# Chunked attention on Trainium2: the last group of transposed scores moved into its own chunk, keys' transfers first, keys' means from the projection's bank

## The chip, the cores and the metric

One of the cores of one Trainium2 chip runs the whole program. The metric is the device time of one execution in microseconds, from the median of several executions. A separate execution is recorded by the hardware profiler; all rows below are from it.

Engines: PE is TensorE's matmul (PEld its weight load), DVE is VectorE, ACT is ScalarE, POOL is GpSimd, SP is SyncE, which here issues nearly all transfers.

## The reference

x is 4096 tokens by 256. A layer of mixture-of-experts FFN, chunked attention and the same FFN again, each on a layer norm of x and added to x. The change touches attention alone:

```python
q, k, v = proj(wq, bq), proj(wk, bk), proj(wv, bv)   # 32 chunks of 128 tokens, 16 heads of 16
s_intra = jnp.einsum('bhctd,bhcsd->bhcts', q, k) * scale
a_intra = jax.nn.softmax(s_intra, axis=-1)
intra = jnp.einsum('bhcts,bhcsd->bhctd', a_intra, v)
k_means, v_means = k.mean(axis=3), v.mean(axis=3)     # one mean per chunk and head
s_inter = jnp.einsum('bhctd,bhjd->bhctj', q, k_means) * scale
s_inter = jnp.where(causal[None, None, :, None, :], s_inter, -jnp.inf)
inter = jnp.einsum('bhctj,bhjd->bhctd', jax.nn.softmax(s_inter, axis=-1), v_means)
out = einsum('bse,fe->bsf', intra + inter, wo) + bo
```

## The kernel before

Attention works in 8 blocks (b, `NB`) of 512 tokens, each of 4 chunks (j, `TPB`) of 128; n = 4b + j. Every engine has its own program; they meet in semaphores, and the order on each engine is written out by hand. Values are kept as a high and a low part (fp32r), and a projection is three matmuls per half of the contraction (`split3`).

Around chunk n PE runs in this order (`chunk` on PE): `piece(0)`; the scores groups 2 and 3 of chunk n+2, with the products of group 0 of chunk n between them; the turn of the heads of chunk n-1; the turn of the inter probabilities; then products, the turned scores of chunk n+1 (`scores_turned`, L1794, groups 0 to 3 in one bank `ST`, each waiting for ACT's exponential of the group before), output projection, inter scores; `piece(1)` and `piece(2)`; the turned scores' group 3 of chunk n+1; scores groups 0 and 1 of chunk n+3; products of group 3; `piece(3)`. The scores are made twice: once with the queries in rows, of which DVE takes the row maxima (`maximum`, L1566), and once turned, with the maxima as extra rows of the stack (`shift_turn`, ACT's `shift`, SP's `load_shift`), so that ACT's exponential (`probs`, L1414) needs no further pass.

The pieces are the work for later blocks. In a block's chunk 0 they are the values of block b+1; in chunk 1 the turning of x of block b+2 (`x_turn`, L1730) and the keys' and values' means of block b+1 (`key_means`, `value_means`, with the sums of x that DVE makes in `x_low`, L1509); in chunks 2 and 3 the queries' and keys' projection of block b+2 (`project`). Three turn banks `TB` serve all of these in turn; `take` makes PE wait until the last user of a bank is done, for the keys' projection until DVE has made the low part (`keys_low`, L1535).

DVE in a chunk: two maxima, low part of the heads, parts of the maxima, `piece(0)`, output, `inter_heads`, in chunk 2 the statistics of x of block b+3 (L175, waits for its load) and in chunk 3 its norm, `piece(1)`, `inter(n+1)`, `piece(2)`, two maxima, `heads(n)` (L1603 to L1607). The products of group 0 of the next chunk wait for `heads` (`o_chain`).

Projected queries and keys go to DRAM and come back rearranged by heads: `store_q` (L1242), `store_k` (L1251), `load_q` (L1258), `load_k` (L1269, six transfers of 64 KB for each of four places, each of which waits until all turned scores of the chunk that used the place are made). SP's order in a chunk: the next shift; in chunk 0 the output of the last block, `store_k`, `load_q`, `load_k(b+1, 0)`; then `load_k(b+1, j+1)`; in chunk 0 `load_x(b+3)` (L1232); in chunk 3 `store_q(b+2)`. The wait in `load_k` reads:

```python
at_least(sp, sem["st_mm"], 4 * (TPB * (b - 1) + j + 1))
```

The run-up ahead of chunk 0 projects blocks 0 and 1 and makes the scores of chunks 0 and 1 and half of chunk 2.

Of the kernel before, what the change touches and what calls it, by code (L numbers as in the profile page):

```python
# [15 lines left out]
P = 128  # L16
TOK = 4096
D = 256
# [1124 lines left out]
V_PIECE, MEANS_PIECE, PART_PIECE = (0, 2), (2, 3), (0, 2)  # L1143
# [12 lines left out]
def attention(nc, name, con, x_in, out, w_in, bias_in, row_bias_in, pairs, pair_rows, q_rows, k_rows):  # L1156

    with ExitStack() as ctx:
# [12 lines left out]
        XA = m.sb("x_means_again", [P, DC, P])  # L1171
        KT = m.sb("k_means", [P, DC, NC])
# [26 lines left out]
                 "x_means", "q_mm", "k_mm", "v_mm", "km_mm", "vm_mm", "q_ready", "q_hi", "q_lo", "k_hi", "k_lo",  # L1199
# [16 lines left out]
        def _(sp):  # L1216
# [44 lines left out]
            def load_k(b, j):  # L1261
# [4 lines left out]
                for t in range(TERMS):  # L1266
                    for a in range(2):
# [18 lines left out]
            store_q(0)  # L1286
            store_k(0)
            sp.wait_ge(sem["q_stored"], 16 * 2 * DC)
            for j in range(TPB):
                load_first(j)  # L1290
                load_k(0, j)
            store_q(1)
            for n in range(2):
                load_shift(n)
            for n in range(NC):
                b, j = n // TPB, n % TPB
                if n + 2 < NC:
                    load_shift(n + 2)
                if j == 0:
                    if b:  # L1300
                        sp.wait_ge(sem["y_ready"], TPB * b)
                        sp.dma_start(out_v[:, (b - 1) * TPB:b * TPB, :],
                                     Y[(b - 1) % 2][:]).then_inc(stored[(b - 1) % 2], 16)
                    if b + 1 < NB:
                        store_k(b + 1)
                        load_q(b + 1)
                if b + 1 < NB:
                    if j == 0:
                        load_k(b + 1, 0)
                    if j < TPB - 1:  # L1310
                        load_k(b + 1, j + 1)
                if j == 0 and b + XBUF < NB:
                    load_x(b + XBUF)
                if j == 3 and b + 2 < NB:
                    store_q(b + 2)
            sp.wait_ge(sem["y_ready"], NC)
# [5 lines left out]
        def _(pool):  # L1322
# [47 lines left out]
            pool.memset(XK[:], 0.0).then_inc(sem["clear"], 1)  # L1370
            pool.wait_ge(nm.xn_ready, TPB)
# [11 lines left out]
        def _(act):  # L1383
            nm.root(act, 0, 0)
            act.wait_ge(sem["w_loaded"], 48)
            for k in range(4):
# [51 lines left out]
            def chunk(n):  # L1438
# [12 lines left out]
                piece(0)  # L1451
                if n:
# [11 lines left out]
                if nxt:  # L1464
                    probs(n + 1, r, 3)
# [6 lines left out]

            for c in range(DC):
                x_high(0, c)
            for g in range(DC):
# [3 lines left out]
            nm.root(act, 1, 1)  # L1479
# [539 lines left out]
```

## Time and profile before

| | |
|---|---|
| median of 3 runs | 2138.72 us (2136.32 to 2150.28) |
| the profiled execution | 2133.9 us, span 2131.8 us |
| attention's share of the span | from 831.5 to 1297.4 us |
| busy over the span | PE 1946.4 us (91%), DVE 1416.8 (66%), ACT 775.6 (36%), POOL 443.1 (21%) |
| mean granted clock of TensorE | 0.960 |

The busy time of a matmul is modelled and overlaps with the next one's, so a group's cost on PE is better read from start to start. A wait is idle time of an engine and who ended it. The granted clock is a share of 2.4 GHz; the only other level is 1.2 GHz (0.50).

### The profile page before, as it was taken

What the parts mean: (1) busy time and instruction counts of PE and PEld (TensorE: products, weight loads), DVE (VectorE), ACT (ScalarE), POOL (GpSimd) and SP (SyncE); (2) the same over time, 40 slices, a digit from 0 to 9 for tenths busy, and PEclk for the clock granted to TensorE, in tenths of its full rate; (3) what the DMA queues carried; (4) which work ended last, traced back from release to release, by engine and by line L of the source; (5) the groups of instructions that cost most, each with busy time, mean ns of one, the idle gap of its engine ahead of it and who ended that gap; (6) DMA issues with size and microseconds to landing.
All of it is one profiled execution on the core that took longest, in us unless ns stands there. A gap on an engine that the chain in (4) does not pass through costs nothing. (4 is left out here: it accounts for less than half of the span.)

```text
span 2131.8 us, 36160 instructions
## 1 busy us (share of the span) xinstructions
PE 1946.4 (91%) x12540; PEld 1722.4 (81%) x12540; DVE 1416.8 (66%) x3020; ACT 775.6 (36%) x1354; POOL 443.1 (21%) x352
## 2 busy tenths in 40 slices
PE   5999799999999994799999994899799999999996
PEld 4788688888888883688988984787688888888886
DVE  6775477767677763576777654776367677777773
ACT  6333233333333332244444434533233333333331
POOL 0001132332323232011111110001022323232322
PEclk9999899999999997799999997999899999999998
DMA  6412444443544432434554414522344535444441
GB/s 225 108 24 41 117 111 122 106 124 106 125 109 120 112 81 67 154 111 123 139 129 109 120 41 148 164 30 33 87 120 105 127 102 124 114 116 114 118 113 20
DMA packets 154362, 227.04 MB, mean 107 GB/s; under 512 B 23893, under 2 KB 102293, under 8 KB 154005
## 3 DMA queue, kind: packets, MB, share of 16 engines
q1 hardware_dynamic: 121236, 182.71, 29.6%
q0 software_dynamic: 33024, 43.01, 11.9%
q8 instruction: 60, 0.98, 0.2%
q14 instruction: 42, 0.34, 0.1%
HBM read 170.09 MB, written 63.44 MB: 110 GB/s over the span
## 5 line engine op out<-in xcount | busy, mean ns | idle before, releaser
L117 PEld LDWEIGHTS f_e_o<-f_w_part,f_e_h_part 128*128 128x128 f32 x3072 | 406.1, 190 | 29.9 <-DVE f_e_h_part L386 9.0
L117 PE MATMUL f_e_o<-f_w_part,f_e_h_part 128*128 128x256 f32 x3072 | 414.6, 285 | 7.7 <-DVE f_e_h_part L386 7.7
L117 PE MATMUL f_e_g<-f_xth,f_w_part 128*128 128x512 f32 x1024 | 372.5, 405 | 21.5 <-PEq L143 21.5
L363 ACT ACTIVATE f_e_gelu<-f_e_g 128x512 f32<-128x512 f32 x256 | 154.0, 601 | 615.4 <-PE f_e_g L117 615.4
L117 PE MATMUL f_e_u<-f_xth,f_w_part 128*128 128x512 f32 x1024 | 361.8, 394 | 0.0
L370 DVE TENSOR_TENSOR f_e_h<-f_e_gelu,f_e_u 128x512 f32<-128x512 f32 x256 | 175.5, 686 | 260.7 <-ACT f_e_gelu L363 169.7
L996 DVE TENSOR_TENSOR f_w_part<-f_w_raw,f_w_part 128x768 fp32r<-128x768 f32 x248 | 236.2, 952 | 71.9 <-ACT f_w_part L955 71.8
L117 PEld LDWEIGHTS f_e_g<-f_xth,f_w_part 128*128 128x128 f32 x1024 | 194.5, 190 | 58.7 <-issue 21.8
L117 PEld LDWEIGHTS f_e_u<-f_xth,f_w_part 128*128 128x128 f32 x1024 | 193.2, 189 | 44.3
L955 ACT ACTIVATE f_w_part<-f_w_raw 128x768 fp32r<-128x768 f32 x248 | 209.4, 844 | 28.0 <-DMA f_w_raw<-in_expert_w 27.7
L117 PE MATMUL f_e_g<-f_xtl,f_w_part 128*128 128x512 f32 x512 | 203.6, 398 | 0.0
L117 PE MATMUL f_e_u<-f_xtl,f_w_part 128*128 128x512 f32 x512 | 200.5, 392 | 0.0
L386 DVE TENSOR_TENSOR f_e_h_part<-f_e_h,f_e_h_part 128x512 fp32r<-128x512 f32 x256 | 177.3, 693 | 8.8
L916 POOL DMA_INDIRECT f_gathered<-table,f_index x120 | 123.4, 1029 | 265.0 <-DVE f_index L328 236.6
L926 POOL DMA_INDIRECT x_after_ffn<-f_e_out,f_index x60 | 105.8, 1763 | 279.1 <-ACT f_e_out L968 247.2
L926 POOL DMA_INDIRECT out<-f_e_out,f_index x60 | 106.2, 1770 | 276.9 <-ACT f_e_out L968 263.2
L1835 PE MATMUL at_heads_ps<-at_v,at_probs_t 128*128 128x102 f32 (+5 forms) x1024 | 136.1, 277 | 10.9 <-DVE at_heads L1605 10.1
L1835 PEld LDWEIGHTS at_heads_ps<-at_v,at_probs_t 128*128 128x128 f32 x1024 | 129.3, 197 | 15.3 <-issue 13.9
L377 DVE CAST f_e_h_part<-f_e_h 128x512 fp32r<-128x512 f32 x256 | 112.9, 441 | 8.8
L117 PEld LDWEIGHTS f_s_o<-f_w_part,f_s_h_part 128*128 128x128 f32 x768 | 100.6, 192 | 20.2 <-DVE f_s_h_part L386 9.1
L1414 ACT ACTIVATE at_probs_t<-at_scores_t 128x512 f32<-128x512 f32 x128 | 76.5, 597 | 111.0 <-PE at_scores_t L1794 111.0
L117 PEld LDWEIGHTS f_e_u<-f_xtl,f_w_part 128*128 128x128 f32 x512 | 96.7, 189 | 21.1
(228 smaller groups left out, 2952.3 us busy)
## 6 DMA issues: line engine op xcount, KB each, us to landing
f_w_raw<-in_expert_w SPq DMA_DIRECT2D x248, 384.0 KB, 3.1
at_k_stack<-k_rows SPq DMA_DIRECT2D x192, 64.0 KB, 4.0
at_q_stack<-q_rows SPq DMA_DIRECT2D x21, 512.0 KB, 8.0
table<-f_p_xn SPq DMA_DIRECT2D x16, 512.0 KB, 4.7
q_rows<-at_q_part SPq DMA_DIRECT2D x32, 256.0 KB, 2.5
k_rows<-at_k_part SPq DMA_DIRECT2D x32, 256.0 KB, 3.1
f_p_x<-in_x SPq DMA_DIRECT2D x8, 512.0 KB, 7.3
x_after_ffn<-f_s_y POOLq DMA_DIRECT2D x8, 512.0 KB, 6.1
```

The source lines that it names most:

```text
L117: ins = pe.matmul(out, lhs[a], rhs[b], start=first and n == 0, stop=last and n == 2, skip_group_check=True)
L363: self.nc.scalar.activation(self.GEL[u % 2][:], self.GP[u % 2][:], ACT.Gelu).then_inc(self.gelu_done, 1)
L370: dve.tensor_tensor(self.HF[u % 2][:], self.GEL[u % 2][:], self.UP[u % 2][:], ALU.mult).then_inc(self.hf_ready, 1)
L377: ins = engine.tensor_copy(self.HP[u % 2][0][:], self.HF[u % 2][:])
L386: engine.tensor_tensor(self.HP[u % 2][1][:], self.HF[u % 2][:], self.HP[u % 2][0][:].bitcast(F32), ALU.subtract).then_inc(self.ready, 1)
L916: pool.indirect_dma_start(XG[q][:, t, :], None, table, bass.IndirectOffsetOnAxis(IDX[q][:, t:t + 1], 0)).then_inc(gathered[q], 16)
L926: pool.indirect_dma_start(acc, bass.IndirectOffsetOnAxis(IDX[q][:, t:t + 1], 0), EO[q][:, t, :], None, compute_op=ALU.add).then_inc(scatte ...
L955: nc.scalar.activation(W[0][:, place(u), :], WR[:, u % RAW, :], ACT.Copy).then_inc(w_hi, 1)
L996: dve.tensor_tensor(W[1][:, place(u), :], WR[:, u % RAW, :], W[0][:, place(u), :].bitcast(F32), ALU.subtract).then_inc(w_lo, 1)
L1414: nc.scalar.activation(PT[r][i][:], ST[:], ACT.Exp, scale=SCALE).then_inc(sem["exp_ready"], 1)
L1835: ins = pe.matmul(OB[:, h * (HD + 1):e * (HD + 1)], PT[j % 2][i][:, q * P:(q + 1) * P], V[s][:, j, h:e, :].rearrange("p h d -> p (h d)"), ...
```

## The change

PE makes group 3 of the turned scores of chunk n inside chunk n, behind `piece(0)` and scores group 2, and scores group 3 moves ahead of the products of group 0; ACT's exponential of the group moves likewise. The small matmuls of the keys' means go; DVE reduces each bank of the keys' projection (`key_sums`), scales the sums and adds the bias, and the bank is free with the sum. SP stores and loads the keys at the head of a block's chunk 0, ahead of the next shift; the queries' load moves into chunk 3 of the block before, the x load from chunk 0 into chunk 1, the output behind both. The run-up is put in another order on all engines; part of the first keys' load is issued by ACT, and the first stores go out part by part (`store_first`). The diff, cut:

```diff
-V_PIECE, MEANS_PIECE, PART_PIECE = (0, 2), (2, 3), (0, 2)
+V_PIECE, MEANS_PIECE, PART_PIECE = (0, 2), 3, (0, 2)
...
-            def load_k(b, j):
+            def load_k(b, j, halves=(0, 1)):
...
                         r = HD * a
                         sp.dma_start(KB[2 * HD * t + r:2 * HD * t + r + HD, j, :, a, :].bitcast(F32),
...
+                for g in range(DC):
+                    for k, ready in enumerate((high, low)):
+                        sp.wait_ge(sem[ready], g + 1)
+                        sp.dma_start(rows[k, g * P:(g + 1) * P, :], parts[k][:, g, :].bitcast(F32)).then_inc(sem[stored_], 16)
+
+            store_first(QP, q_rows, "q_hi", "q_lo", "q_stored")
+            store_first(KP, k_rows, "k_hi", "k_lo", "k_stored")
             sp.wait_ge(sem["q_stored"], 16 * 2 * DC)
-            for j in range(TPB):
+            load_first(0)
+            load_k(0, 0, (0,))
+            for j in range(1, TPB):
+                if j == TPB - 1:
+                    load_shift(0)
                 load_first(j)
                 load_k(0, j)
             store_q(1)
-            for n in range(2):
-                load_shift(n)
+            store_k(1)
+            load_shift(1)
+            load_q(1)
             for n in range(NC):
                 b, j = n // TPB, n % TPB
+                if j == 0 and b + 1 < NB:
+                    if b:
+                        store_k(b + 1)
+                    load_k(b + 1, 0)
                 if n + 2 < NC:
                     load_shift(n + 2)
-                if j == 0:
-                    if b:
-                        sp.wait_ge(sem["y_ready"], TPB * b)
-                        sp.dma_start(out_v[:, (b - 1) * TPB:b * TPB, :],
-                                     Y[(b - 1) % 2][:]).then_inc(stored[(b - 1) % 2], 16)
-                    if b + 1 < NB:
-                        store_k(b + 1)
-                        load_q(b + 1)
-                if b + 1 < NB:
-                    if j == 0:
-                        load_k(b + 1, 0)
-                    if j < TPB - 1:
-                        load_k(b + 1, j + 1)
-                if j == 0 and b + XBUF < NB:
+                if j < TPB - 1 and b + 1 < NB:
+                    load_k(b + 1, j + 1)
+                if j == 0 and b:
+                    sp.wait_ge(sem["y_ready"], TPB * b)
+                    sp.dma_start(out_v[:, (b - 1) * TPB:b * TPB, :],
+                                 Y[(b - 1) % 2][:]).then_inc(stored[(b - 1) % 2], 16)
+                if j == 1 and b + XBUF < NB:
                     load_x(b + XBUF)
                 if j == 3 and b + 2 < NB:
                     store_q(b + 2)
+                    load_q(b + 2)
...
                 piece(0)
+                probs(n, n % 2, 3)
                 if n:
                     heads_high(n - 1)
                 inter_turned(n)
                     probs(n + 1, r, 2)
                 piece(1)
                 piece(2)
-                if nxt:
-                    probs(n + 1, r, 3)
                 if n == 0:
                     nm.root(act, 2, 0)
...
+            for k in range(2):
+                weights_high(k)
             for c in range(DC):
                 x_high(0, c)
+            for k in range(2, 4):
+                weights_high(k)
...
             nm.root(act, 1, 1)
+            act.wait_ge(sem["k_stored"], 16 * 2 * DC)
+            act.wait_ge(sem["k_zeroed"], 1)
+            for t in range(TERMS):
+                act.dma_start(KB[2 * HD * t + HD:2 * HD * (t + 1), 0, :, 1, :].bitcast(F32),
+                              k_parts[K_KIND[t]][:, HD:2 * HD, 0:P].rearrange("p r x -> r p x")).then_inc(k_loaded[0], 16)
             for c in range(DC):
                 x_high(1, c)
             for g in range(DC):
                 queries(1, 1, g, TB[2 - g])
-            for g in range(DC):
-                keys_high(1, g, TB[g])
+            keys_high(1, 0, TB[0])
             shift(0)
+            keys_high(1, 1, TB[2])
+            probs(0, 0, 0)
             shift(1)
-            for i in range(4):
+            for i in range(1, 3):
                 probs(0, 0, i)
...
-            def key_means(b):
-                dve.wait_ge(sem["km_mm"], b + 1)
-
+            def key_sums(b, g, t=None):
+                t = t or TB[TURN_PIECE[PART_PIECE[g]]]
+                dve.tensor_reduce(KS[:, g, :], t[:].rearrange("p (t k) -> p t k", k=P), AX_X,
+                                  ALU.add).then_inc(sem["k_sums"], 1)
+                dve.wait_ge(sem["k_sums"], DC * b + g + 1)
+                if first(b):
+                    dve.wait_ge(sem["clear"], 2)
                 at_least(dve, sem["km_ready"], DC * b)
-                for g in range(DC):
-                    dve.tensor_scalar(KT[:, g, :], TB[TURN_PIECE[MEANS_PIECE[0]]][:, g * NC:(g + 1) * NC],
-                                      BC[:, 1, g:g + 1], None, ALU.add).then_inc(sem["kt_ready"], 1)
+                dve.tensor_scalar(KT[:, g, b * TPB:(b + 1) * TPB], KS[:, g, :], 1.0 / P, BC[:, 1, g:g + 1], ALU.mult,
+                                  ALU.add).then_inc(sem["kt_ready"], 1)
...
-                        if j == 1 and k in MEANS_PIECE:
-                            (key_means, value_means)[MEANS_PIECE.index(k)](b + 1)
+                        if j == 1 and k == MEANS_PIECE:
+                            value_means(b + 1)
...
                             keys_low(b + 2, PART_PIECE.index(k))
+                            key_sums(b + 2, PART_PIECE.index(k))
...
+            weights_low(2)
             statistics(1)
...
-            x_means(0)
-            for k in range(2, 4):
-                weights_low(k)
             norm(1)
...
             for c in range(DC):
                 x_low(1, c)
-            for g in range(DC):
-                queries_low(1, 1, g)
-            for g in range(DC):
-                keys_low(1, g, TB[g])
-            for n in range(2):
-                for i in range(4):
-                    maximum(n, i)
-                maximum_parts(n)
-            key_means(0)
-            value_means(0)
-            x_means(1)
+            for i in range(2):
+                maximum(0, i)
+            queries_low(1, 1, 0)
+            for i in range(2, 4):
+                maximum(0, i)
+            maximum_parts(0)
+            queries_low(1, 1, 1)
+            keys_low(1, 0, TB[0])
+            key_sums(0, 0, ST)
+            for i in range(2):
+                maximum(1, i)
+            keys_low(1, 1, TB[2])
+            for i in range(2, 4):
+                maximum(1, i)
+            maximum_parts(1)
+            key_sums(0, 1, IB)
+            x_means(0)
             for i in range(2):
                 maximum(2, i)
+            key_sums(1, 0, TB[0])
+            key_sums(1, 1, TB[2])
+            value_means(0)
             inter(0)
+            weights_low(3)
+            x_means(1)
...
-                t_ = bank or take(TURN_PIECE[PART_PIECE[g]], ("q_hi", "k_lo")[k], DC * b + g + 1)
+                t_ = bank or take(TURN_PIECE[PART_PIECE[g]], ("q_hi", "k_sums")[k], DC * b + g + 1)
...
-            def key_means(b):
+            def value_means(b):
                 pe.wait_ge(sem["x_means"], 2 * DC * (b + 1))
-                t_ = take(TURN_PIECE[MEANS_PIECE[0]], "kt_ready", DC * (b + 1))
-                for g in range(DC):
-                    for c in range(DC):
-                        ins = pe.matmul(t_[:, g * NC:(g + 1) * NC], WR[:, 1, c, g * P:(g + 1) * P], XK[:, c, :],
-                                        start=c == 0, stop=c == DC - 1)
-                ins.then_inc(sem["km_mm"], 1)
-
-            def value_means(b):
-                t_ = take(TURN_PIECE[MEANS_PIECE[1]], "vb_ready", b + 1)
+                t_ = take(TURN_PIECE[MEANS_PIECE], "vb_ready", b + 1)
...
                 piece(0)
                 if far:
                     scores(n + 2, b2, j2, b2 % 2, 2)
-                products(n, b, j, s, 0)
+                scores_turned(n, j, s, 3)
                 if far:
                     scores(n + 2, b2, j2, b2 % 2, 3)
+                products(n, b, j, s, 0)
                 if n:
                     heads_turn(n - 1)
                 inter_turn(n)
                         pe.wait_ge(sem["km_ready"], DC * (b1 + 1))
                     inter_scores(n + 1, j1, b1 % 2)
                 piece(2)
-                if nxt:
-                    scores_turned(n + 1, j1, b1 % 2, 3)
...
-            pe.wait_ge(sem["w_lo"], 4)
+            pe.wait_ge(sem["w_lo"], 3)
             values(0, 0, TB[0])
             values(0, 1, OB)
             pending[0] = (sem["v_ready"], TPB // 2)
             for c in range(DC):
                 x_turn(1, c)
-            for g in range(DC):
-                project(1, 0, g, take(2 - g, "q_hi", DC + g + 1))
-            for g in range(DC):
-                project(1, 1, g, take(g, "k_lo", DC + g + 1))
-            for n in range(2):
-                for i in range(4):
-                    scores(n, 0, n, 0, i)
-                shift_turn(n)
-            pe.wait_ge(sem["clear"], 3)
-            key_means(0)
-            value_means(0)
+            for i in range(2):
+                scores(0, 0, 0, 0, i)
+            project(1, 0, 0, take(2, "q_hi", DC + 1))
+            for i in range(2, 4):
+                scores(0, 0, 0, 0, i)
+            project(1, 0, 1, take(1, "q_hi", DC + 2))
+            project(1, 1, 0, take(0, "k_sums", DC + 1))
+            shift_turn(0)
+            for i in range(2):
+                scores(1, 0, 1, 0, i)
+            project(1, 1, 1, take(2, "k_sums", DC + 2))
+            for i in range(2, 4):
+                scores(1, 0, 1, 0, i)
+            pe.wait_ge(sem["k_sums"], 1)
+            pe.wait_ge(sem["pairs_marked"], 16)
+            scores_turned(0, 0, 0, 0)
+            shift_turn(1)
             for i in range(2):
                 scores(2, 0, 2, 0, i)
+            scores_turned(0, 0, 0, 1)
+            value_means(0)
+            scores_turned(0, 0, 0, 2)
             pe.wait_ge(sem["km_ready"], DC)
             inter_scores(0, 0, 0)
-            pe.wait_ge(sem["pairs_marked"], 16)
-            for i in range(4):
-                scores_turned(0, 0, 0, i)
+            pe.wait_ge(sem["w_lo"], 4)
```

## Rows read from the trace of the kernel before

**Rows 1.** Busy time by stretch: us, each engine (instructions), PE clock, DMA, GB/s

```profile
831.50:891.92 60.42, 34.96 (x142) 28.80 (x143) 33.68 (x87) 17.26 (x29) 13.02 (x10) 0.67 0.47 156
...
908.84:1297.42 388.58, 365.41 (x2786) 345.49 (x2786) 261.75 (x663) 161.39 (x306) 52.02 (x65) 0.97 0.40 104
```

**Rows 2.** Waits of PE from 905 to 1290: total us, times, longest

```profile
PE at_heads_ps L1835 <- DVE at_heads L1605: 10.1, 17, 0.9
PE at_scores L1777 <- DMA at_k_stack<-k_rows: 8.4, 5, 2.7
PE at_turn L1730 <- DVE at_v L1544: 4.6, 1, 4.6
```

**Rows 3.** SP in order: start, us; last, keys' loads, ns min/median/max

```profile
1034.38 2.67 SPq L1269 DMA_DIRECT2D at_k_stack<-k_rows  x6
...
1055.24 2.60 SPq L1251 DMA_DIRECT2D k_rows<-at_k_part  x4
...
1060.57 5.62 SPq L1269 DMA_DIRECT2D at_k_stack<-k_rows  x12
...
L1269 SPq DMA_DIRECT2D at_k_stack<-k_rows x192: 302/430/1574, 859.7 to 1243.0; - x192
```

**Rows 4.** Busy time of PE from scores group 0 to group 2

```profile
920.87:924.55 3.68, 3.68 (x25) 1.00 0.33 92
970.12:976.78 6.66, 6.66 (x22) 0.53 0.49 108
1021.90:1025.59 3.69, 3.69 (x23) 1.00 1.15 222
1070.56:1075.88 5.32, 5.32 (x22) 0.68 0.75 165
1122.96:1129.73 6.77, 6.77 (x22) 0.52 0.38 88
```

**Rows 5.** Order of time on PE: the keys' means of one block

```profile
1018.40 0.98 PE L1755 MATMUL at_turn<-at_x_means,at_w_raw 128*128 128x32 f32 x8
```

**Rows 6.** PE in order, around the third and fourth chunk of a block

```profile
1024.01 1.74 PE L117 MATMUL at_turn<-at_xt_part,at_w_part 128*128 128x512 f32 x6
...
1038.06 1.11 PE L1835 MATMUL at_heads_ps<-at_v,at_probs_t 128*128 128x102 f32 x8 [0.71 <-DVE at_heads L1605]
...
1047.78 1.67 PE L117 MATMUL at_turn<-at_w_part,at_xt_part 128*128 128x256 f32 x12
...
1049.64 1.11 PE L1835 MATMUL at_heads_ps<-at_v,at_probs_t 128*128 128x102 f32 x8
```

**Rows 7.** DVE in order, those chunks; last, x sums, ns min/median/max

```profile
1031.39 1.40 DVE L175 BATCH_NORM_STATS2 at_stats<-at_x 128x6 f32<-128x256 f32 x4
...
1046.97 0.75 DVE L1535 SCALAR_TENSOR_TENSOR at_k_part<-at_turn,at_bias_col,at_k_part 128x512 fp32r<-128x512 f32 x1
...
L1509 DVE TENSOR_REDUCE at_x_sum<-at_turn x16: 679/688/692, 843.5 to 1176.6; 128x4 f32<-128x512 f32 x16
```

**Rows 8.** Issues and landings: x of attention (its five), x of the FFN, keys

```profile
DMA to landing us min/median/max: 5.9/8.4/9.8
...
f_p_x<-x_after_attention SPq DMA_DIRECT2D x1, 512.0 KB, 4.3
...
at_k_stack<-k_rows SPq DMA_DIRECT2D x6, 64.0 KB, 2.1
```

**Rows 9.** Order of time in the run-up, PE and ACT

```profile
857.07 2.93 PE L117 MATMUL at_turn<-at_w_part,at_xt_part 128*128 128x256 f32 x12 [3.31 <-DVE at_w_part L1674]
...
861.46 1.04 PE L1730 MATMUL at_turn<-const_ident,at_xn 128*128 128x128 f32 x8
...
891.92 2.79 PE L117 MATMUL at_turn<-at_w_part,at_xt_part 128*128 128x256 f32 x12
...
862.09 1.09 ACT L1390 ACTIVATE at_xt_part<-at_turn 128x512 fp32r<-128x512 f32 x2 [7.52 <-PE at_turn L1730]
```

**Rows 10.** Order of time on ACT in chunk 0

```profile
903.59 1.28 ACT L186 ACT_TABLE_LOAD   x1
```

More of the change, by code:

```diff
@@ L1171, in attention @@
         XA = m.sb("x_means_again", [P, DC, P])
+        KS = m.sb("k_sum", [P, DC, TPB])
         KT = m.sb("k_means", [P, DC, NC])
@@ L1198, in attention @@
         names = ("w_loaded", "w_hi", "w_lo", "clear", "k_zeroed", "pairs_copied", "pairs_marked", "xt_mm", "x_hi", "x_lo", "x_sums",
-                 "x_means", "q_mm", "k_mm", "v_mm", "km_mm", "vm_mm", "q_ready", "q_hi", "q_lo", "k_hi", "k_lo",
+                 "x_means", "q_mm", "k_mm", "v_mm", "vm_mm", "q_ready", "q_hi", "q_lo", "k_hi", "k_lo", "k_sums",
                  "q_stored", "k_stored", "q_loaded", "v_ready", "kt_ready", "km_ready", "vb_ready", "vm_ready",
@@ L1266, in load_k @@
                 for t in range(TERMS):
-                    for a in range(2):
+                    for a in halves:
                         r = HD * a
@@ L1284, in load_first, with store_first @@
                                  ).then_inc(first_loaded[j], 16)
-            store_q(0)
-            store_k(0)
-            sp.wait_ge(sem["q_stored"], 16 * 2 * DC)
-            for j in range(TPB):
+            def store_first(parts, rows, high, low, stored_):
+                for g in range(DC):
[4 more added lines that the diff above has]
+            store_first(KP, k_rows, "k_hi", "k_lo", "k_stored")
+            sp.wait_ge(sem["q_stored"], 16 * 2 * DC)
+            load_first(0)
[3 more added lines that the diff above has]
+                    load_shift(0)
                 load_first(j)
@@ L1370, in _ @@
             pool.memset(XK[:], 0.0).then_inc(sem["clear"], 1)
+            pool.memset(KT[:], 0.0).then_inc(sem["clear"], 1)
             pool.wait_ge(nm.xn_ready, TPB)
@@ L1385, in _, with weights_high @@
             act.wait_ge(sem["w_loaded"], 48)
-            for k in range(4):
+            def weights_high(k):
                 nc.scalar.activation(W[0][:, k], WR[:, k], ACT.Copy).then_inc(sem["w_hi"], 1)
@@ L1540, in values @@
                 if first(b):
-                    dve.wait_ge(sem["clear"], 3)
+                    dve.wait_ge(sem["clear"], 4)
                 dve.wait_ge(sem["v_mm"], 2 * b + v + 1)
@@ L1558, in value_means @@
                 at_least(dve, sem["vm_ready"], 2 * b)
-                dve.tensor_tensor(VB[:], TB[TURN_PIECE[MEANS_PIECE[1]]][:, 0:D], BR[:, 0, :],
+                dve.tensor_tensor(VB[:], TB[TURN_PIECE[MEANS_PIECE]][:, 0:D], BR[:, 0, :],
                                   ALU.add).then_inc(sem["vb_ready"], 1)
@@ L1866, in piece @@
                             values(b + 1, V_PIECE.index(k))
-                        if j == 1 and k in MEANS_PIECE:
-                            (key_means, value_means)[MEANS_PIECE.index(k)](b + 1)
+                        if j == 1 and k == MEANS_PIECE:
+                            value_means(b + 1)
                     if b + 2 < NB:
```

## The prediction, made before the change was run

> **What bounds the kernel now.** The page says that PE is busy for 91% of the span, and its slices put the low stretches at the stage borders. I therefore went first to the busy time by stage. Attention runs from 831.5 to 1297.4. Its run-up to chunk 0 takes 60.4 us with PE busy for 35.0 at a granted clock of 0.67, and the chunks behind the first take 388.6 with PE busy for 365.4 [rows 1]. So PE bounds the chunks, and what can be won is idle time of PE, its work, and its clock. The list of waits for those chunks names three: products held by DVE's heads (17 times, 10.1 us), scores held by the transfer of the keys' stack (5 times, 8.4 us), and one wait of 4.6 us on DVE in the first chunk [rows 2]. The order of time then shows what stands around them.
>
> **The keys' transfers.** SP issues the storing of the keys of a block only behind the output and the next shift, then the queries' load, then the keys' load at 1060.6 [rows 3]; the scores of the next block need it at 1070. Five times PE waits for it. The same stretch of work, scores to scores, takes 3.68 us at granted clock 1.00. Three of the five waits were followed by a fall towards the lower level (1.2 GHz in place of 2.4), and the stretch took 6.66, 5.32 and 6.77; behind another of the five it took 3.69 at 1.00, no fall [rows 4]. Against 3.68 the falls cost 2.98 + 1.64 + 3.09 = 7.7 us. The change stores and loads the keys first. The store starts when the keys' low parts are there, about at the chunk's start (1047.7 [rows 7]) instead of 1055.2. Now the queries' load (1.5 MB) stands ahead of it. At the rate of that queue in the trace, 1 MB stored in 5.3 us (from 1055.24 to 1060.57) and the queries' 1.5 MB at the same pace in 8, both are done some 10 us into the chunk, and the keys land some 16 us in, where 22 are allowed (a block's first chunk starts at 1047.78 [rows 6], and its scores of the next block come in the second chunk, at about 1069.7). The wait goes: **-8.4**, and its falls: **-7.7**. Behind it on SP stands the next shift, which now leaves 12 to 13 us into the chunk and is needed at about 16; margin 1 us, cost between 0 and 1 us in six blocks; I take **+1**.
>
> **Keys' means.** PE loses eight small matmuls in each of seven blocks inside the loop. They are busy for 0.98 us [rows 5], of which the next group overlaps some 0.15. 7 x 0.83 = **-5.8** (bounds 0, where the wait for the keys behind them would have taken it in, and 6.9). In their place DVE reduces both projection banks of each block: 0.688 a piece by the same reduction of the x sums [rows 7], and a small operation behind it that waits for the sum, at some 0.2; 0.9 in all. The first of a chunk's two lies in a gap of DVE ahead of the inter heads. The second is on the path: the bank is freed by the sum, no longer by the low part. Today the low part ends at 1047.7 and PE takes the bank at 1047.78 without delay [rows 6, 7]. Then it is free at 1048.4, and the values (1.5), scores (0.3), turned scores (0.5) and scores (0.3) end at 1051.0; today the same pieces with the turned group earlier end at 1049.64 + 0.3. So it costs 1.0, in six blocks: **+6.0** (bounds 0, were all of it under other work, and 6 x 1.8 = 11, both reductions open).
>
> **The last turned group.** It is moved, not removed: one group (0.5 us) leaves the end of a chunk and comes back ahead of the first products of the next. In chunks in which PE waits there for DVE's heads it fills nothing new, since DVE's chain from the inter scores over two maxima to the heads has its length in any case. What is won is the fourth scores group, which now runs inside the wait that ends at 1038.06 [rows 6] and not after it: about 0.3 us. 17 waits of 0.59 on average [rows 2]: 17 x 0.3 = **-5.1** (bounds 0 and 10.1).
>
> **What waits for the moved group.** The loads of the keys' part 1 to 3 wait for all four turned groups of the chunk that used that place, and the fourth now runs in the next chunk. SP stands at this wait, and behind it stands the load of a new x block, which the change also puts from a block's first chunk into its second. Take the block at 1024. The third chunk starts there (0.5 us earlier without the turned group), project 1.6, scores 0.25, turned group 0.5: 1025.9. Six keys' loads take 2.67 us to issue [rows 3]: the x load leaves at 1028.6. DVE wants it at 1031.39 for its statistics [rows 7]. How long does it take? The five in attention landed after 5.9 to 9.8 us behind a full queue; in the last FFN's preparation the same 512 KB landed after 4.3, and keys' loads in a quiet queue after 2.1 [rows 8]. Here the queue is quiet, so I take 4.3: landing at 1032.9, DVE stands 1.5 us. From the statistics to the heads DVE has hardly a gap, and PE waits for it at 1038.06 already [rows 6], so all of it reaches PE. What lands within 2.8 us costs nothing. Five blocks: **+7.5** (bounds 5 x 1.2 and 5 x 5.6 = 28 by the median landing of 8.4). The gap of PE grows to about 2 us, and after five waits on the keys three falls were seen, at 2.6 us each; with some work inside the gap I take 1 us each: **+5** (0 to 13).
>
> **The run-up.** Today PE turns the second block at 861.46 and starts chunk 0 at 891.92 [rows 9]. With the third weights' low part made earlier PE's values follow the projections without their wait of 3 us, and the second block is turned at about 857.4, 4 us sooner. ACT now waits for the keys' store (some 858) and issues three loads ahead of its x copies; the trace has no transfer issued by ACT, so its price is bounded by the shortest and longest issue of SP for such a load, 0.30 and 1.57 us each [rows 3]; I take 0.5, near the median of 0.43, and the copies start at 859.3 instead of 862.1. From there DVE has some 20 us of work nearly without gaps (ten maxima, four key sums of 0.9, low parts, means), and PE's value means wait for the third key sum. That puts chunk 0 at 883.2: 8.7 sooner, less the turned group that moved into chunk 0 (1.1 at the low clock): **-7.6** (0 to -14).
> ACT's three loads run beside SP's three. The Trainium skill, "DMA: Bandwidth & Descriptors", section "Issuing engines are not separate DMA queues", says that issuing from a second engine saves only the sequencer's time, usually small against the transfer. Here six issues take 2.67 us and such a load lands in 2.1 [rows 3, 8], so the saving is not small; were it, the run-up would give 6.3 in place of 7.6.
> In chunk 0 ACT's root for the third block no longer stands behind the last turned group's exponential: its table load starts at 903.59 right behind it [rows 10]; the third one ends about 2.2 us sooner, and now the load starts there. DVE's norm and PE's 4.6 us wait behind it shrink by that: **-2.2**.
>
> **The sum.** Gains 8.4 + 7.7 + 5.8 + 5.1 + 7.6 + 2.2 = 36.8; losses 1 + 6 + 7.5 + 5 = 19.5; net -17.3 us. The profiled execution took 2133.9 (span 2131.8), the median of the runs is 4.8 above it at 2138.7; taken off the median: 2121.
>
> **The rivals.**
> - The late x load stays below what the clock minds, and the key sums hide in part: 1 us each of stall, no falls, 3 for the sums. For it: the stall is broken by three short groups. Against: three of the five waits on the keys, with 8.4 us in all, were followed by falls. 2121 - 2.5 - 5 - 3 = 2111. Chance 0.28.
> - The other side: the x load lands as late as it did in attention so far, 8.4 us. Stall 5.6 x 5 = 28, with falls of 13: gains 36.8 against 48, 2150. It decides from a landing of 7.8 us on: the gains less the other losses, 36.8 - 12, are 24.8, or 5.0 for each of five, on top of the 2.8 that cost nothing. Against: those five stood behind a queue at its limit. Chance 0.10.
> - The run-up gives nothing, since DVE, which gets four more reductions there, is as late with chunk 0 as PE was: 2129. Chance 0.12.
> - The change doesn't do what it says of the keys: the queries' 1.5 MB, now ahead, holds their store and the 16.1 us of waits and falls stay: 2137. Against: 6 us of margin. Chance 0.08.
> - My forecast, 2121, own range 2112 to 2130: 0.42.
>
> **How the numbers follow.** Under the first rival and the forecast's lower edge lie the low cases; 2103 adds the run-up's far bound, and 2140 takes in all but the late landing: that leaves out about 2 in 10. About 1% is what a measurement of this kernel can tell from no change: 2117.3 and 2160.1. Below lies nearly all of the first rival (0.27) and a third of the forecast (0.15): 0.42. Above only a part of the other side with more of the same: 0.05. Within: 0.53.
>
> **What the profile after would show.** The wait of scores on the keys' stack gone, and no stretch at 0.5 behind it; statistics of DVE waiting for the x transfer in each third chunk, five times, 1 to 2 us (this is the step I am least sure of); values of PE waiting for the key sum in each block's first chunk; the products' wait for heads smaller by 0.3 a time; chunk 0 starting some 52 us after attention's start in place of 60.4. The prediction is wrong if the x load's landing is far from 4.3 us, if the next shift arrives after its turned scores, or if falls of the clock come at other places.

## The result, and the profile after

The changed kernel took 2122.59 us (median of 4, 2121.29 to 2126.61) beside 2139.09 for the kernel before: ratio 0.9919, 95% interval 0.9891 to 0.9947. 0.0081 of 2138.6 is 17.3 us. The profiled execution took 2121.3 (span 2119.2).

The busy time of the changed kernel by stretch: first attention's run-up to chunk 0, then chunk 0 to the last store, then the part behind chunk 0, from PE's first turning of x in chunk 1 on, as in the second of [rows 1] (us, each engine with its instructions, PE clock, DMA share, GB/s):

```profile
831.81:887.06 55.25, 29.68 (x130) 24.13 (x131) 36.59 (x90) 17.46 (x29) 13.26 (x11) 0.69 0.77 200
887.06:1288.92 401.86, 373.37 (x2822) 352.86 (x2822) 275.30 (x707) 167.71 (x317) 54.87 (x67) 0.96 0.36 103
...
903.11:1288.92 385.81, 360.60 (x2734) 340.46 (x2734) 266.17 (x673) 161.53 (x307) 53.93 (x65) 0.97 0.36 103
```

Against [rows 1] the run-up is 5.2 us shorter (60.4 to 55.25) and the part behind chunk 0 only 2.8 (388.6 to 385.8). Attention as a whole, from SP's first issue to that of its last store, went from 465.9 us to 457.1: 8.8. The other 3.8 us of the 12.6 us between the two spans (2131.8 and 2119.2) lie in the two FFNs, whose code is the same. Over all fourteen profiles of this study what lies outside attention varied from 1660.0 to 1667.1 (before: 1665.9, after: 1662.1), with no pattern by version. So the comparisons below go by the ratio of medians, and by the length of attention in the profile, not by spans.

What PE waited for from 905 to 1290 in the changed kernel (total us, times, longest):

```profile
PE at_scores L1803 <- DVE at_minus_max L1590: 6.4, 9, 1.1
PE at_scores_t L1820 <- DMA at_q_stack<-at_minus_max_t: 6.3, 3, 3.0
PE at_turn L117 <- DVE at_k_sum L1571: 5.3, 6, 0.9
PE at_heads_ps L1861 <- DVE at_heads L1629: 1.9, 2, 0.9
```

Beside [rows 2]: the 8.4 us on the keys' stack are gone. Heads fell from 10.1 to 1.9, but scores now wait for DVE's maxima, and the key sums' 5.3 are new. So are 6.3 us on the transfer of a shift, the largest surprise. SP in order shows why:

```profile
1043.55 1.31 SPq L1259 DMA_DIRECT2D at_q_stack<-q_rows  x3
1045.04 2.14 SPq L1252 DMA_DIRECT2D k_rows<-at_k_part  x4
1056.72 2.70 SPq L1270 DMA_DIRECT2D at_k_stack<-k_rows  x6
1059.52 0.64 SPq L1278 DMA_DIRECT2D at_q_stack<-at_minus_max_t  x1
```

The store at 1045.04 stands behind the queries' 1.5 MB (such stores landed after 8.6 us at the median, after 3.1 in the kernel before), and SP stands at the wait for it until 1056.72. The shift, whose data were ready at 1051, stands behind both. PE and its clock answer so (order of time on PE at two of the three places, then the windows behind them):

```profile
1007.91 1.09 PE L1820 MATMUL at_scores_t<-at_q_stack,at_k_stack 100*128 100x128 f32 x4 [3.01 <-DMA at_q_stack<-at_minus_max_t]
...
1062.10 0.78 PE L1820 MATMUL at_scores_t<-at_q_stack,at_k_stack 100*128 100x128 f32 x4 [1.99 <-DMA at_q_stack<-at_minus_max_t]
```

```profile
1008.00:1018.00 10.00, 10.00 (x48) 9.95 (x48) 2.73 (x6) 2.65 (x5) 0.00 (x0) 0.50 0.26 82
1062.00:1067.00 5.00, 4.90 (x29) 4.88 (x30) 1.11 (x3) 1.46 (x3) 0.00 (x0) 0.66 0.53 169
1085.00:1090.00 5.00, 4.88 (x30) 4.70 (x29) 3.85 (x11) 1.95 (x5) 0.00 (x0) 0.66 0.22 58
```

Ten microseconds at the lower level (0.50, 1.2 GHz) follow the 3.01 us wait, some three and a half the one of 1.99; behind the third wait on a shift, of 1.34 us, the clock stayed at 1.00. The fall at 1085 follows a stall of DVE on the late x load and, behind it, 1.06 us of PE's wait for the maxima. DVE stood 1.64 us for x on average (DVE's waits, then the landings of these five x loads, min/median/max):

```profile
DVE at_stats L175 <- DMA at_x<-x_after_ffn: 8.2, 5, 1.9
```

```profile
DMA to landing us min/median/max: 4.2/4.4/4.7
```

### The profile page after: what moved, and what is told of

The parts are those of the page before. It is cut to its first block and busy times, and to the rows that moved or that the text cites. A ratio compares the mean times of both kernels' runs of the same rounds, so it can differ in the third digit from the quotient of the medians.

```text
span 2119.2 us, 36060 instructions
## 1 busy us (share of the span) xinstructions
PE 1936.9 (91%) x12476; PEld 1713.3 (81%) x12476; DVE 1424.8 (67%) x3036; ACT 775.1 (37%) x1354; POOL 443.5 (21%) x353
```

## The experiments

Each version was timed beside the kernel before. "Attention" is its length in the profiled execution. The kernel before had medians of 2138.56, 2135.29 and 2137.66 us in the three sets of runs, so ratios are compared; 0.001 is 2.1 us. The intervals reach about 0.002 to 0.003 either way, so a difference between two versions is uncertain by some 7 us. Where a smaller one is given below, the ratio alone doesn't show it, and what speaks for it are the waits in the two profiles. Attention's length comes from one execution each. The expectations count from medians, 2122.6 for the changed kernel and 2106.6 for the run both; the text goes by ratios.

| version | median us | ratio, 95% | attention us |
|---|---|---|---|
| before | 2138.6 | 1 | 465.9 |
| changed kernel | 2122.59 | 0.9919 (0.9891 to 0.9947) | 457.1 |
| x_front | 2117.39 | 0.9900 (0.9877 to 0.9923) | 449.5 |
| shift_between | 2112.04 | 0.9869 (0.9844 to 0.9894) | 443.0 |
| old_group3 | 2123.15 | 0.9927 (0.9903 to 0.9951) | 455.8 |
| keys_first | 2135.93 | 0.9987 (0.9965 to 1.0009) | 474.4 |
| both | 2106.58 | 0.9856 (0.9835 to 0.9877) | 439.2 |
| keys_shift | 2118.95 | 0.9924 (0.9905 to 0.9944) | 449.6 |
| scores_behind | 2131.98 | 0.9977 (0.9958 to 0.9996) | 470.6 |
| old_means | 2139.22 | 1.0024 (0.9998 to 1.0050) | 469.7 |
| both_old_group3 | 2102.21 | 0.9831 (0.9809 to 0.9853) | 438.7 |
| both_scores_behind | 2108.23 | 0.9860 (0.9838 to 0.9882) | 447.0 |
| both_old_means | 2108.33 | 0.9858 (0.9835 to 0.9882) | 439.1 |
| both_late_wait | 2100.30 | 0.9826 (0.9804 to 0.9849) | 434.8 |

The theory: the keys' transfers are worth the 16 us that the prediction gave them, and the shift, now behind them on SP, takes most of it back. The rival: falls of the clock come whatever the transfers do, and the gain has other sources.

### The shift out of the keys' way: shift_between

```diff
                     if b:
                         store_k(b + 1)
-                    load_k(b + 1, 0)
                 if n + 2 < NC:
                     load_shift(n + 2)
+                if j == 0 and b + 1 < NB:
+                    load_k(b + 1, 0)
```

> The changed kernel with one edit: in a block's first chunk the next shift is loaded between the storing of the keys and the loading of their part 0, in the 11 us in which SP waits for the store. Theory (the shift stands on SP behind the keys' load, 3 waits of turned scores with 6.3 us in all, two of them followed by a clock fall): the waits on the shift gone, 6.3 us and 2 to 4 us of falls less, 2112 to 2116. Rival (the keys' load of part 0 is pushed late by the shift's own wait and the wait on the keys' stack comes back): scores wait for the keys' stack again, 2120 to 2126.

SP in order after this edit:

```profile
1034.65 1.82 SPq L1252 DMA_DIRECT2D k_rows<-at_k_part  x4
1040.67 0.64 SPq L1278 DMA_DIRECT2D at_q_stack<-at_minus_max_t  x1
1046.31 5.53 SPq L1270 DMA_DIRECT2D at_k_stack<-k_rows  x12
```

The shift leaves inside the 11.7 us in which SP stands for the store anyway. No wait on a shift and none on the keys' stack is left; attention is 14.1 us shorter, the median ratio 0.0050 lower, 10.7 us. The theory holds; its price is the 6.3 us of waits and the falls behind them.

### The x load: x_front, and both edits together

```diff
+                if j == 0 and b + XBUF < NB:
+                    load_x(b + XBUF)
                 if j == 0 and b:
...
-                if j == 1 and b + XBUF < NB:
-                    load_x(b + XBUF)
```

> The changed kernel with one edit: the load of a new x block goes back from a block's second chunk into its first, behind the keys' part 1. Theory (the late x load stalls DVE's statistics by 1.64 us in each of five blocks and PE with it, and a clock fall follows some of these): statistics' wait of 8.2 us over five gone, PE about 8 us shorter plus 2 to 4 us of falls; 2111 to 2114 against 2122.6 of the changed kernel. Rival (PE waits for DVE's chain there anyway, and the stall is taken in): statistics' wait gone, time 2121 to 2123.

> The changed kernel with both edits: the x load back in a block's first chunk, and the shift loaded between the storing and the loading of the keys. Theory (two separate stalls): their gains of 5.2 and 10.6 us against 2122.6 add up, 2105 to 2109; neither the wait on the shift nor DVE's wait for x is left. Rival (the two share their clock falls, or the x load ahead delays the keys' loads): 2110 to 2114.

DVE's wait for x is gone in both. x_front came out at 2117.4, between its theory (2111 to 2114) and its rival (2121 to 2123). By the ratio x_front gives 4.1 us against the changed kernel; on top of shift_between it gives 2.8. Alone they lower the ratio by 0.0019 and 0.0050, together by 0.0063: nearly additive. What the stall costs PE is read from its waits with the shift out of the way; first shift_between, then both:

```profile
PE at_scores L1804 <- DVE at_minus_max L1591: 6.0, 9, 1.0
```

```profile
PE at_scores L1804 <- DVE at_minus_max L1591: 2.9, 5, 0.8
```

In shift_between DVE still stood 7.7 us in five stalls for x, but PE's waits differ by 3.1 only, and no low clock followed any of the five: it was 1.00 in the ten microseconds behind each. So under half of DVE's stall reached PE.

### The keys' transfers alone: keys_first, keys_shift

The kernel before, with SP's order alone changed. keys_first has the changed kernel's order of keys and shift, keys_shift the shift between the store and the load (the old places of the three calls, not shown, go):

```diff
+                if j == 0 and b + 1 < NB:
+                    store_k(b + 1)
+                    load_k(b + 1, 0)   # keys_shift: behind the next load_shift
                 if n + 2 < NC:
                     load_shift(n + 2)
...
                     store_q(b + 2)
+                    load_q(b + 2)
```

> The kernel before with SP's order alone changed: in a block's first chunk the keys are stored and their part 0 loaded ahead of the shift and the output, and the queries' load goes to the end of the block before. The x load stays in the first chunk. Theory (the keys' wait of 8.4 us and the clock falls behind it, 7.7 us, are most of the change's gain, and the shift behind the keys' load gives some back): 8.4 + 7.7 less 6 for the shift's waits and some falls, net -6 to -12 against the kernel before, 2127 to 2133. Rival (the shift's wait takes the place of the keys' one with its falls): 2136 to 2140.

> The kernel before with the keys first on SP, as in the run keys_first, but with the shift loaded between the storing and the loading of the keys. Theory (the keys' wait of 8.4 us and 7.7 us of clock falls are recoverable, and in keys_first the shift's wait of 7.4 us with falls of its own took their place): no wait on the keys' stack, none on the shift, 2138.6 less 12 to 17 is 2122 to 2127. Rival (falls of the clock come at other places whatever the transfers do): 2130 to 2137.

PE's waits in keys_first (first fence) and in keys_shift (second):

```profile
PE at_heads_ps L1836 <- DVE at_heads L1606: 9.2, 16, 0.9
PE at_scores_t L1795 <- DMA at_q_stack<-at_minus_max_t: 7.4, 4, 2.8
PE at_turn L1731 <- DVE at_v L1545: 4.6, 1, 4.6
```

```profile
PE at_heads_ps L1837 <- DVE at_heads L1607: 10.1, 17, 0.9
PE at_turn L1732 <- DVE at_v L1546: 4.6, 1, 4.6
```

keys_shift has [rows 2] to the digit but for the line of the keys' stack, which is gone. It gives 16.3 us by the ratio and 16.3 in attention's length; the prediction had 8.4 + 7.7 = 16.1. (Its median of 2119 lies under the expected 2122 to 2127 because the kernel before was 3 us lower in that set.) In keys_first the keys' wait is gone as well, and 7.4 us of waits on the shift took its place, with a fall behind the one of 2.78 us and behind the one of 1.92 (granted clock 0.54 from 1065 to 1080), none behind the one of 1.01: 2.8 us are left of the gain by the ratio, and its interval takes in no gain at all: here the rival of its expectation came true. Three lines of SP's order decide whether this half of the change is worth anything.

### The other halves, on the changed kernel and on the repaired one

The turned group back at the end of the chunk before (old_group3), the fourth scores group back behind the first products (scores_behind), and the keys' means of the blocks from the third on by matmuls again (old_means). Of the edits the two short ones of PE's order:

```diff
                 piece(2)
+                if nxt:
+                    scores_turned(n + 1, j1, b1 % 2, 3)   # old_group3
...
-                scores_turned(n, j, s, 3)                 # old_group3
-                if far:
-                    scores(n + 2, b2, j2, b2 % 2, 3)      # scores_behind
                 products(n, b, j, s, 0)
+                if far:
+                    scores(n + 2, b2, j2, b2 % 2, 3)      # scores_behind
```

> The changed kernel with the last turned group (scores and probabilities) put back to the end of the chunk before, in the loop and in the run-up; everything else of the change stays. Theory (with the group inside its own chunk the fourth scores group runs inside the wait for DVE's heads, and the group delays the keys' loads and with them the x load): heads' wait of products back near 10 us, but SP's keys' loads one group earlier so that DVE's stall for x falls from 1.64 to about 1.1 each; net 0 to +5 us against the changed kernel, 2122 to 2128. Rival (the move is worth nothing, since DVE's chain sets those chunks in any case): 2119 to 2122.

> The changed kernel with the fourth scores group put back behind the first products; the turned group stays inside its chunk. Theory (the fourth scores group inside DVE's heads wait gives 0.3 us a chunk): heads' wait of products back to 8 us or more in some 17 places, 3 to 5 us slower than the changed kernel, 2125 to 2128. Rival (the order is neutral, DVE's chain or the maxima set those chunks): 2121 to 2124.

> The changed kernel with the keys' means of the blocks from the third on made by TensorE again, out of the x means, by eight small matmuls in a block's second chunk; no sums of the keys on DVE in the loop. The first two blocks keep the sums. Theory (6 matmul groups cost 0.83 us each, 5.0 in all, and the key sums cost the bank 0.9 us each, 5.3 in all): the wait on the key sum gone, 5 us of PE work back, within 1 us of 2122.6. Rival (the key sum's wait is mostly other idle time moved): 2 to 5 us slower, 2125 to 2128.

old_group3 came out as the changed kernel, within 2 us. Its edit leaves the fourth scores group ahead of the first products, so it takes back the turned group's move alone. Two opposite things moved in it: the waits on the shift rose to 8.4 us, and DVE's wait for x fell from 8.2 us to none (the expectation had 1.1 in each block), though the x load stayed in the second chunk. So it was the turned group's move that made the x load late, as the prediction had said: the keys' loads ahead of it on SP wait for that group.

The other two lost 12.4 and 22.5 us by the ratio (9.4 and 16.6 by the medians), far more than either theory gave. PE's waits on the shift in old_means, then the clock of old_means and of scores_behind:

```profile
PE at_scores_t L1838 <- DMA at_q_stack<-at_minus_max_t: 12.2, 6, 3.6
```

```profile
890.00:1290.00 400.00, 375.52 (x2804) 355.41 (x2804) 262.70 (x682) 165.22 (x311) 54.69 (x66) 0.95 0.36 102
890.00:1290.00 400.00, 373.12 (x2740) 353.66 (x2739) 269.70 (x689) 164.35 (x311) 53.60 (x65) 0.94 0.37 102
```

In old_means the shift's wait doubled (12.2 us in six places), and both spent more time at the lower clock than the changed kernel (0.97 over the same stretch). Not all of it can come from the shift: from 890 to 905, some 60 us ahead of the first late shift, both stood at 0.50 where the changed kernel had 0.84, and both reached the first turning of x in chunk 1 some 4 and 5 us later after attention's start. Why isn't shown. The three were run again with both SP edits in place:

> The version with both SP edits, and the last turned group back at the end of the chunk before (loop and run-up). Theory (the group's move is worth the fourth scores group inside the heads wait, 0.3 us a chunk by the prediction, and 2.2 us in chunk 0): heads' wait of products about 4 us in 12 places as in the run old_group3, the wait on DVE's values of 4.6 us in chunk 0 back; 2 to 6 us slower than 2106.6, 2109 to 2113. Rival (worth nothing, as in the run old_group3, which came out equal to the changed kernel): 2105 to 2108.

> The version with both SP edits, and the fourth scores group put back behind the first products. Theory (0.3 us in each of 17 places, 5.1 in all, and most of the 9.4 us seen in the run scores_behind was clock falls that started from the shift's wait): 2110 to 2113. Rival (the order itself breeds the falls): 2115 to 2118.

> The version with both SP edits, and the keys' means of the blocks from the third on made by TensorE again, no sums in the loop. Theory (5.0 us of matmuls come back, 5.3 us of waiting on the key sums go; the 16.6 us lost in the run old_means came from the shift's wait, 12.2 us instead of 6.3, and its falls): within 2 us of 2106.6. Rival (the matmuls cost PE more than the sums' wait): 2110 to 2118.

PE's waits of both_old_group3, and of both:

```profile
PE at_heads_ps L1863 <- DVE at_heads L1631: 4.0, 12, 0.9
PE at_turn L117 <- DVE at_k_sum L1573: 2.7, 6, 0.4
...
PE at_scores L1805 <- DVE at_minus_max L1592: 1.0, 3, 0.4
```

```profile
PE at_turn L117 <- DVE at_k_sum L1572: 5.3, 6, 0.9
...
PE at_heads_ps L1862 <- DVE at_heads L1630: 1.9, 2, 0.9
```

Now the three differ from the run both by some 5 us at most, so the large losses needed the two late transfers; what links them to the falls stays open. The means are worth 0.4 us by the ratio, that is nothing clear of noise. Without the sums PE waits 1.7 us in six places for the keys' low part, so the sums added 3.6 us of waiting and not 5.3, against the matmuls' 5 by estimate. The turned group's move is worth nothing: 2.1 us less on heads, but 1.9 more on the maxima (2.9 against 1.0) and 2.6 more on the key sums, since the group had covered half of each. Its undoing was expected to cost 2 to 6 us and measured 0.0025 faster, with intervals that overlap, and 0.5 us in attention's length. So no gain of the move is seen. Heads' wait of 10.1 us in keys_shift is 4.0 here: most of its fall belongs to the order of the fourth scores group, which this edit keeps. The order of the fourth scores group is worth 0.9 us by the ratio. The profiled execution of both_scores_behind was the slowest of its six, with heads' wait at 7.4 in 17 places and 7.8 us more attention; how much of that is the order's and how much the clock's stays open. The median lies below the expected 2110 to 2113, but the uncertainty of the difference takes in the predicted 5.1 us.

### The run-up: both_late_wait

```diff
-            pe.wait_ge(sem["w_lo"], 4)
             for n in range(NC):
...
             def output(n):
+                if n == 0:
+                    pe.wait_ge(sem["w_lo"], 4)
```

> The version with both SP edits, and PE's wait for the low part of the fourth weights (2.6 us ahead of chunk 0 in the changed kernel) moved to the first output product that reads it, in chunk 1. Theory (this wait is part of why the run-up gave 4.4 us instead of 7.6): chunk 0 starts 2 to 3 us sooner, 2104 to 2106. Rival (PE stands 2 to 3 us later in chunk 0 for DVE's maxima instead, since DVE is as late as PE): 2106 to 2108.

In the changed kernel PE stood ahead of chunk 0 for a part of the weights that chunk 1 reads first. The order of time there on PE, on DVE and on POOL:

```profile
887.06 2.93 PE L117 MATMUL at_turn<-at_w_part,at_xt_part 128*128 128x256 f32 x12 [2.60 <-DVE at_w_part L1699]
```

```profile
845.67 0.68 DVE L1699 TENSOR_TENSOR at_w_part<-at_w_raw,at_w_part 128x512 fp32r<-128x512 f32 x1
...
885.03 1.98 DVE L1699 TENSOR_TENSOR at_w_part<-at_w_raw,at_w_part 128x512 fp32r<-128x512 f32 x1
```

```profile
884.13 2.33 POOL L1339 TENSOR_TENSOR at_x_plus_bias<-at_x,at_bias_row 128x1024 f32<-128x1024 f32 x1
```

With the wait at its reader, the run-up of both (first row) became that of both_late_wait (second):

```profile
831.85:887.09 55.24, 29.94 (x131) 24.36 (x131) 36.54 (x90) 17.35 (x29) 13.27 (x11) 0.69 0.76 199
```

```profile
829.15:881.07 51.92, 29.06 (x130) 23.79 (x131) 33.99 (x86) 17.33 (x29) 10.42 (x10) 0.70 0.75 201
```

Chunk 0 starts 3.3 us sooner after attention's start, and attention is 4.5 us shorter; the ratio gives 6.4, of which the rest is within its interval. The expectation had 1 to 3 us, as it took 2 to 3 us for the start of chunk 0. (The 4.4 us that it gives the run-up are 5.2 from attention's start to chunk 0.) This is the fastest version: 2100.30 us, ratio 0.9826 to the kernel before, where the changed kernel has 0.9919.

## Why the prediction came out as it did, point by point

The whole was forecast at -17.3 us and came at 17.3 by the ratio (the interval is 11 to 23). Its terms, by ratios times 2138.6:

| term | predicted | measured |
|---|---|---|
| keys' wait and its falls | -16.1 | -16.3 (keys_shift) |
| means, key sums, group, run-up, root | -14.7 | -14.5 (both less keys_shift) |
| the next shift late | +1 | +9.4 (x_front less both) |
| x load late, and its falls | +12.5 | +4.1 (changed kernel less x_front) |

The last two missed, in opposite directions, and their sum of 13.5 is the same. The agreement of the total is owed to that: it is luck, and each measured term is itself uncertain by some 7 us.

- **Keys' transfers**: the mechanism and the size held.
- **The next shift** failed: "the next shift, which now leaves 12 to 13 us into the chunk and is needed at about 16; margin 1 us". Without its wait for the key sum the chunk would have begun at 1043.77. The shift left 15.8 us later (1059.52) and landed 18.3 later, where PE wanted it 16.3 later (1060.1): needed when it was forecast, but late, as the store behind the queries took 11.7 us from issue to the keys' load, where the text had both transfers done some 10 us into the chunk. Its pace was right: 5.3 and 8 us are 13.3, and from the queries' issue at 1043.55 to 1056.72 it took 13.2. What was wrong is when they start. To be done by 10 the queries must leave some 3 us ahead of the chunk; they left at its start, behind the storing of the queries, issued at 1039.37. The landing isn't what was missed: with issue at 12 to 13 and need at 16, a margin of 1 us already holds some 2 to 3 us for it, and it took 2.6. The cost was put at 0 to 1 us a block; the falls of the clock that the text priced behind the keys' waits were not priced here, behind a wait of the same kind.
- **The x load**: landing 4.3 assumed, 4.4 measured; stall 1.5 assumed, 1.64 measured. What failed is "so all of it reaches PE": 3.1 of 7.7 did. And of five stalls one was followed by a fall in the changed kernel and none in shift_between, where the text took 1 us each.
- **Key sums and means**: +6.0 against 5.3 waited, in six places of 0.9; of which 1.7 would be there without the sums. Net with the matmuls 0.2 was predicted, and 0.4 measured the other way, neither clear of zero.
- **The last turned group**: "What is won is the fourth scores group", -5.1. Heads' wait fell by 8.2, 6.1 of it already in both_old_group3, where the turned group stays in its old place, but 5.4 us of waits on the maxima came, 1.9 where x is not late. Undoing the group's move cost nothing (both_old_group3), undoing the scores' order 0.9 us by the ratio (both_scores_behind), with the 5.1 inside its uncertainty. So the wait behaved as forecast, and the time won by it is not shown.
- **The run-up**: chunk 0 was to start 8.7 us sooner before the group's 1.1 was taken off; it started 5.2 sooner, and 8.5 with both_late_wait. The three loads took ACT 1.82 us, where 1.5 was assumed. What the text left out is PE's own wait for the fourth weights, which cost 3.3 us; it had DVE's chain alone set the start.
- **ACT's root**: -2.2 predicted; PE's wait behind DVE's values went from 4.6 to 2.7, -1.9.

The five small terms are shown as a sum only. Singly, the run-up (5.2), the root (1.9), the scores' order (0.9) and the means (0.4) come to 8.4 of the 14.5, with nothing for the group; attention's length puts the sum at 10.4 (keys_shift less both). The 6 us left over are of the size of the intervals of two ratios and stay open.

The rivals: the first, of a late x load that stays harmless (1 us of stall each, no falls), was wrong in the stall and near in the price: 4.1 us against its 5.0. The x load landed early enough, so the side that ended slower fell; the keys' wait didn't remain; the run-up gave less than forecast, but not nothing.

## What to carry to other kernels

When a transfer is moved ahead in a queue that waits in order, look for what is pushed behind the wait that comes with it, and put that into the wait's own gap: here the place of one small transfer decided over 9 to 13 of the 16 us that the move had to give. Date each transfer of a queue from the wait that it stands behind, not from the start of the chunk, and price a wait with the clock fall that follows waits of its length elsewhere in the trace, knowing that not each such wait brings one. Don't judge other edits on a version that stands at such a margin; repair it first. Place a semaphore wait at the first reader, not ahead of the loop.

## What the runs showed of the hardware

**A fall of the clock can be longer than what came before it.** In keys_first PE worked at 0.50 for 20 us, behind two waits of 0.34 and 0.81 us, with PE busy for 8.85 of the ten microseconds before (busy time by stretch):

```profile
1234.00:1244.00 10.00, 8.85 (x73) 8.25 (x70) 5.84 (x14) 4.27 (x8) 1.17 (x2) 0.98 0.13 35
1244.00:1254.00 10.00, 10.00 (x48) 9.95 (x48) 2.58 (x7) 2.44 (x5) 0.00 (x0) 0.50 0.06 15
1254.00:1264.00 10.00, 9.76 (x42) 9.13 (x42) 4.97 (x10) 1.82 (x3) 1.05 (x1) 0.50 0.01 2
```

In keys_shift the clock from 1244 to 1264 was 0.91 on average. No run shows why the long fall came in the one and not in the other. A single profile therefore moves by ten microseconds with the falls it happens to catch; keys_first's attention was 8.5 us longer than the kernel before's, while its median was 2.6 us lower.

**VectorE stood while GpSimd worked.** The same subtraction of 128x512 took DVE 0.68 us at 845.67 and 1.98 us at 885.03, while POOL's addition ran from 884.13 to 886.46; 886.46 and 0.68 more is 887.1, where the slow one ended (887.01). The Trainium skill, "SBUF — State Buffer", section "Terms", says that the two share a pair of ports, taken as a lock for a whole instruction, so that the loser blocks. The trace agrees with it: the pair came out alike in the profiles of x_front and both (1.98 us beside 2.33) and of both_late_wait (2.01 beside 2.36).
